# Source rows picked on TensorE: three tiles of a batch by row, or four by feature and turned back

## The diff under test

Four tiles of every batch are picked instead of three (the first batch too), so 28 are gathered. The table is split into two fp32r halves instead of three bf16 parts, without the scores. The halves become TensorE's weights and the spots of all four tiles, 512 columns of fp32r, run through: 49 x 2 products for four tiles, which leave the rows by feature. ScalarE copies them out, four f32 products with `turn_back` (identity, and beside it the source vector by head) turn them back and make the source scores, and ScalarE copies them into the ring. The spots are made and used in groups of three blocks, in four slots. TensorE's order in a batch becomes: sums of the batch before, turning back, two groups (six blocks) of picks for the next batch, scores, three groups (nine blocks), weights, the other twelve groups. The two waits of GpSimd inside a batch (`PAUSES`) go.

```diff
-    SLOTS_OF_PICKS = 2
-    PAUSES = (10, 20)
+    PICKS = 4
+    SPOT_GROUP = 3
+    SPOT_SLOTS = 4
+    SPOT_GROUPS = -(-NB // SPOT_GROUP)
+    AHEAD_OF_SCORES = 2
+    AHEAD_OF_WEIGHTS = 5
...
-        PA = 31
-        parts3 = (X[:, :, :].rearrange("p b f -> p (b f)")[:, 0:PA * 198].bitcast(bf16).rearrange("p (b t f) -> p b t f", t=SPLIT, f=SW),
-                  AR(28168, (NB - PA) * 198).bitcast(bf16).rearrange("p (b t f) -> p b t f", t=SPLIT, f=SW))
-        spots = [AR(13056 + 3136 * t, 3136).bitcast(bf16).rearrange("p (b e) -> p b e", e=P) for t in range(SLOTS_OF_PICKS)]
-        work3 = [AR(21488 + 924 * t, 924).rearrange("p (b f) -> p b f", f=SW) for t in range(2)]
...
-        PARTED = [slice(b, min(b + 7, hi)) for lo, hi in ((0, PA), (PA, NB)) for b in range(lo, hi, 7)]
...
+        XB = NB // 2
+        x_halves = nc.alloc_sbuf_tensor_at("x_halves", [P, XB, HALF, D], f32r, offset=X_at)
+        row_halves = rounded("row_halves", [P, NB - XB, HALF, D], 28168)
+        spots = rounded("spots", [P, SPOT_SLOTS * SPOT_GROUP, PICKS * P], 13056)
+        by_feature = AR(39280, PICKS * P)
+        turn_back = AR(39792, SW)
...
+        HALVED_ROWS = [slice(b, min(b + 7, hi)) for lo, hi in ((0, XB), (XB, NB)) for b in range(lo, hi, 7)]
...
-        source_in = [vec[:, 2 * t:2 * t + 2, :].bitcast(bf16) for t in range(2)]
-        block_at = shift[:, :].bitcast(bf16).rearrange("p (t e) -> p t e", t=2)
...
+        source_in = vec[:, :, :].bitcast(bf16)
+        block_at = hot_at[:, :, :].rearrange("p x e -> p (x e)")
...
-            return 3 if k >= 1 else 0
...
         def gathered(k):
-            return BT - picks(k)
+            return BT - PICKS
...
+                    n = BATCHES * j + k
+                    need(sp, "pick_hot", SPOT_GROUPS * (n - 1) + 1 if n else 0)
+                    row = 1 + BT * k + BT - PICKS
+                    sp.dma_start(source_in, list_d[row:row + PICKS, P:LW].bitcast(bf16).partition_broadcast(P))\
+                      .then_inc(s["sources_in"], 16)
+                sources(0)
                 load_chunk(0)
...
                     if k >= RING:
                         pool.wait_ge(s["seg_sums"], GPB * (n - RING + 1))
                     for i in range(gathered(k)):
                         t = BT * k + i
-                        if k >= RING and i in PAUSES:
-                            pool.wait_ge(s["pick_used"], picked_ahead(j, k - 1) + PAUSES.index(i) + 1)
                         g_.indirect_dma_start(out=ring[n % RING][:, i, :], out_offset=None, in_=table_d[j][:, :],
                                               in_offset=bass.IndirectOffsetOnAxis(ap=other[:, t:t + 1], axis=0))\
                           .then_inc(s[f"rows_in_{n % RING}"], 16)
...
-                for blk in PARTED:
-                    c_.activation(parted(blk)[:, :, 0, :], TAB[:, blk, 0:SW], ACT.Copy).then_inc(s["part_hi"], 1)
-                for c, blk in enumerate(PARTED):
-                    act.wait_ge(s["rest"], part_count(j, c + 1))
-                    c_.activation(parted(blk)[:, :, 1, :], work3[c % 2][:, 0:blk.stop - blk.start, :], ACT.Copy)\
-                      .then_inc(s["part_mid"], 1)
...
+                for blk in HALVED_ROWS:
+                    c_.activation(halves_of(blk, 0), TAB[:, blk, 0:D], ACT.Copy).then_inc(s["part_hi"], 1)
...
                 for k in range(BATCHES):
                     n = BATCHES * j + k
-                    if k == BATCHES - 1:
-                        take_sums(n - 1)
+                    act.wait_ge(s["pick_used"], SPOT_GROUPS * (n + 1))
+                    need(act, "picks_back", n)
+                    c_.activation(by_feature, PS[:, 6, :], ACT.Copy).then_inc(s["picks_copied"], 1)
+                    if k > 0:
+                        take_sums(n - 1, range(0, GPB))
+                    act.wait_ge(s["picks_back"], n + 1)
+                    c_.activation(ring[n % RING][:, BT - PICKS:BT - 1, 0:SW],
+                                  PS[:, 7, 0:3 * SW].rearrange("p (t f) -> p t f", f=SW), ACT.Copy).then_inc(s["rows_picked"], 1)
+                    c_.activation(ring[n % RING][:, BT - 1, 0:SW], PS[:, 1, P:P + SW], ACT.Copy).then_inc(s["rows_picked"], 1)
                     act.wait_ge(s[f"rows_in_{n % RING}"], 16 * rows_through(n))
-                    need(act, "rows_picked", picked_ahead(j, k + 1))
+                    act.wait_ge(s["rows_picked"], 2 * (n + 1))
                     need(act, "scores_turned", n)
                     c_.activation(lined.rearrange("p (h g) -> p g h", h=H), ring[n % RING][:, :, D:SW], ACT.Copy)\
                       .then_inc(s["scores_lined"], 1)
-                    if 0 < k < BATCHES - 1:
-                        take_sums(n - 1)
...
-            def pick_rows(j, k):
-                if k == 1:
-                    pe.wait_ge(s["parts_ready"], 3 * NMG + part_count(j, len(PARTED)))
-                for t in range(picks(k)):
-                    p = picked_ahead(j, k) + t
-                    need(pe, "rows_picked", p - 1)
-                    pe.wait_ge(s["pick_hot"], p + 1)
-                    for b in range(NB):
-                        last = t_.matmul(PS[:, 6 + p % 2, 0:SPLIT * SW], spots[p % 2][:, b, :], parts_of(b).rearrange("p t f -> p (t f)"),
-                                         start=(b == 0), stop=(b == NB - 1))
+            def pick_rows(j, k, groups):
+                n = BATCHES * j + k
+                if groups.start == 0:
+                    need(pe, "picks_copied", n)
+                    if k == 0:
+                        pe.wait_ge(s["parts_ready"], 3 * NMG + len(HALVED_ROWS) * (j + 1))
+                for u in groups:
+                    pe.wait_ge(s["pick_hot"], SPOT_GROUPS * n + u + 1)
+                    for b in range(SPOT_GROUP * u, min(SPOT_GROUP * u + SPOT_GROUP, NB)):
+                        spot = spots[:, SPOT_GROUP * ((SPOT_GROUPS * n + u) % SPOT_SLOTS) + b % SPOT_GROUP, :]
+                        for t in range(HALF):
+                            last = t_.matmul(PS[:, 6, :], half_of(b, t), spot, start=(b == 0 and t == 0),
+                                             stop=(b == NB - 1 and t == HALF - 1))
                     last.then_inc(s["pick_used"], 1)
+            def turn_picks(n):
+                pe.wait_ge(s["picks_copied"], n + 1)
+                need(pe, "rows_picked", 2 * n)
+                for t in range(PICKS):
+                    at = PS[:, 7, t * SW:(t + 1) * SW] if t < 3 else PS[:, 1, P:P + SW]
+                    last = t_.matmul(at, by_feature[:, t * P:(t + 1) * P], turn_back, start=True, stop=True)
+                last.then_inc(s["picks_back"], 1)
...
             for j in range(2):
                 if j == 1:
                     project(j)
+                pick_rows(j, 0, range(0, SPOT_GROUPS))
                 for k in range(BATCHES):
                     n = BATCHES * j + k
-                    if k == BATCHES - 1:
-                        segment_sums(n - 1)
+                    if k > 0:
+                        segment_sums(n - 1, range(0, GPB))
+                    turn_picks(n)
+                    if k + 1 < BATCHES:
+                        pick_rows(j, k + 1, range(0, AHEAD_OF_SCORES))
                     turn_scores(n)
-                    if 0 < k < BATCHES - 1:
-                        segment_sums(n - 1)
+                    if k + 1 < BATCHES:
+                        pick_rows(j, k + 1, range(AHEAD_OF_SCORES, AHEAD_OF_WEIGHTS))
                     turn_weights(n)
                     if k + 1 < BATCHES:
-                        pick_rows(j, k + 1)
-                segment_sums(BATCHES * (j + 1) - 1)
+                        pick_rows(j, k + 1, range(AHEAD_OF_WEIGHTS, SPOT_GROUPS))
+                segment_sums(BATCHES * (j + 1) - 1, range(0, GPB))
...
-            def make_hot(n, k):
-                for x in range(4):
+            def make_hot(n, k, quarters):
+                for x in quarters:
...
-            def weigh(n):
-                dve.wait_ge(s["weights_in"], n + 1)
...
-            def spot(p):
-                j, k, t = pick_list[p]
-                i = picked_to(j, k) - 1
-                source = source_in[(i + 1) % 2]
-                if t == 0:
-                    dve.wait_ge(s[f"source_in{(i + 1) % 2}"], 16 * picks(k) * (i // 2 + 1))
-                    link(v_.scalar_tensor_tensor(block_at, source[:, :, P:2 * P], node_id[:, 0:1], source[:, :, 0:P],
-                                                 ALU.is_equal, ALU.mult))
-                if t == 2:
-                    third = third_source[:, (i + 1) % 2, :]
-                    link(v_.scalar_tensor_tensor(third_at, third[:, P:2 * P], node_id[:, 0:1], third[:, 0:P],
-                                                 ALU.is_equal, ALU.mult))
-                at = block_at[:, t, :] if t < 2 else third_at
-                need(dve, "pick_used", p - 1)
-                for b in range(NB):
```

(189 more changed lines are left out.)

## The computation

```python
xw = (x @ W).reshape(n, H, FH)                      # H = 4, FH = 32
al_s = jnp.einsum('nhf,hf->nh', xw, a_src)
al_d = jnp.einsum('nhf,hf->nh', xw, a_dst)
e = jax.nn.leaky_relu(al_s[src] + al_d[dst], NEG_SLOPE)
m = jax.ops.segment_max(e, dst, num_segments=n)
ee = jnp.exp(e - m[dst])
den = jax.ops.segment_sum(ee, dst, num_segments=n)
alpha = ee / den[dst]
out = jax.ops.segment_sum(alpha[:, :, None] * xw[src], dst, num_segments=n)
```

## The kernel as it stood

| what | value |
|---|---|
| median of 3 runs | 6817.73 us (6814.52 to 6818.07) |
| the profiled execution | 6853.0 us, span 6851.2 us, mean granted clock 0.952 |
| busy over the span | PE 5975.5 (87%), PEld 4418.1 (64%), DVE 5191.0 (76%), ACT 2077.0 (30%), POOL 3202.3 (47%) |
| chain that ended last | POOL 41%, PE 24%, issue 15%, DVE 10%, DMA 7%, ACT 2% |
| busy in 4000 to 4400 us (first attention round) | PE 372.16, DVE 326.03, ACT 71.86, POOL 304.27; clock 0.98 |
| gathers of L957 | first start 2772.1, last start 6651.0; "issue" 867.4 us idle before them, PE 0.6 us |

### One profiled run, no edit

The page is one execution under the profiler, slowest core; times in us unless marked ns, Lnnn a source line. Parts: engine busy times, 40 slices in busy tenths (PEclk is TensorE's granted clock), DMA queues, the critical chain, the costliest instruction groups (busy, mean ns, idle before and its releaser), DMA issues.

```text
span 6851.2 us, 109425 instructions
## 1 busy us (share of the span) xinstructions
PE 5975.5 (87%) x37052; PEld 4418.1 (64%) x37052; DVE 5191.0 (76%) x20792; ACT 2077.0 (30%) x3332; POOL 3202.3 (47%) x3178
## 2 busy tenths in 40 slices
PE   6999989999998887599999899984489999999993
PEld 5999978788786664366666666653256666666662
DVE  7999974788884335688788788867578788888876
ACT  3555544544554443111111111112111111111121
POOL 1122100000000002777777777754777777777763
PEclk9999999999999998799999999996799999999996
DMA  4233267787889992445445455461254454554552
GB/s 150 122 138 125 122 235 267 236 268 248 281 292 235 233 197 76 105 122 133 126 127 137 119 136 133 120 153 41 70 134 128 126 135 119 137 135 124 132 141 74
DMA packets 1154444, 1050.48 MB, mean 153 GB/s; under 512 B 466163, under 2 KB 1005261, under 8 KB 1149686
## 3 DMA queue, kind: packets, MB, share of 16 engines
q1 hardware_dynamic: 1052038, 825.59, 41.5%
q0 software_dynamic: 101904, 218.78, 12.4%
HBM read 587.40 MB, written 357.02 MB: 138 GB/s over the span
## 4 chain that ended last, share of the span: by engine, by line
POOL 41%; PE 24%; issue 15%; DVE 10%; DMA 7%; ACT 2%; SPq 1%; POOLq 0%; DVEq 0%; ACTq 0%
POOL arena L957 38%; PE PS L1348 14%; DMA arena<-counts 6%; PE PS L1276 4%; DVE arena L1803 4%; DVE arena L1805 2%; PE PS L1586 2%; POOL arena L965 2%; PE PS L1573 1%; ACT turned_pieces L1085 1%; POOL segment_terms L938 1%; PE PS L1375 1%; PE PS L1632 0%; PE PS L1476 0%; DMA segment_sums<-arena 0%
## 5 line engine op out<-in xcount | busy, mean ns | idle before, releaser
L957 POOL DMA_INDIRECT arena<-table,arena x2848 | 2756.7, 968 | 868.0 <-issue 867.4
L1586 PE MATMUL PS<-X,arena 128*128 128x396 bf16 x8928 | 1554.8, 331 | 0.0
L1586 PEld LDWEIGHTS PS<-X,arena 128*128 128x128 bf16 x8928 | 866.9, 97 | 629.3 <-issue 5.0
L1348 PE MATMUL PS<-count_pieces,node_halves 128*128 128x512 f32 (+1 forms) x4704 | 1086.8, 389 | 32.0 <-ACT count_pieces L1027 15.6
L2268 DVE TENSOR_SCALAR arena<-shift 128x128 bf16<-128x128 bf16 x9408 | 1054.8, 216 | 3.3
L1348 PEld LDWEIGHTS PS<-count_pieces,node_halves 128*128 128x128 f32 x4704 | 858.7, 190 | 205.8 <-issue 19.8
L1586 PE MATMUL PS<-arena 128*128 128x396 bf16 x5184 | 920.2, 330 | 0.0
L1573 PE MATMUL PS<-arena 128*128 128x132 f32 x6272 | 870.9, 298 | 9.8 <-ACT arena L1186 6.6
L1573 PEld LDWEIGHTS PS<-arena 128*128 128x128 f32 x6272 | 809.8, 203 | 62.7 <-ACT arena L1186 19.4
L1276 PE MATMUL PS<-arena 128*128 128x49 bf16 x7936 | 804.1, 279 | 24.8 <-DVE arena L1805 22.9
L1276 PEld LDWEIGHTS PS<-arena 128*128 128x128 bf16 x7936 | 776.5, 150 | 55.6 <-issue 46.3
(11 more groups left out here) (399 smaller groups left out, 4732.7 us busy)
## 6 DMA issues: line engine op xcount, KB each, us to landing
arena<-counts SPq DMA_DIRECT2D x315, 896.0 KB, 4.8
segment_sums<-arena SPq DMA_DIRECT2D x96, 2176.0 KB
counts<-arena SPq DMA_DIRECT2D x31, 3136.0 KB, 9.4
arena<-table,arena POOLq DMA_INDIRECT x2848
arena<-score_planes SPq DMA_DIRECT2D x98, 128.0 KB
vec<-edge_rows SPq DMA_DIRECT2D x192, 64.0 KB
arena<-counts SPq DMA_DIRECT2D x21, 448.0 KB, 3.3
arena<-table SPq DMA_DIRECT2D x2, 3332.0 KB
```

The source lines that it names most:

```text
L957: g_.indirect_dma_start(out=ring[n % RING][:, i, :], out_offset=None, in_=table_d[j][:, :], in_offset=bass.IndirectOffsetOnAxis(ap=other[: ...
L1348: last = t_.matmul(PS[:, 2 + g % 2, 0:w].rearrange("p (u r) -> p u r", r=CK), X2[:, blk, t, :], PC[:, n % 3, 0:units(g), b, :], start=(blk ...
L1586: last = t_.matmul(PS[:, 6 + p % 2, 0:SPLIT * SW], spots[p % 2][:, b, :], parts_of(b).rearrange("p t f -> p (t f)"), start=(b == 0), stop= ...
```

## Timing with the edit

Change in run time: +0.45%.

| | before | after |
|---|---|---|
| median of 6 runs, us | 6815.09 (6812.72 to 6818.07) | 6845.63 (6841.81 to 6851.31) |
| ratio | | 1.0045, 95% interval 1.0032 to 1.0058 |
| gathers of the table in the two rounds | 2848 | 2744 |
| one gather with the gap behind it, profiled execution | 1.273 us | 1.325 us |

What follows compares the result with a forecast made beforehand. The prediction took the tighter TensorE and VectorE loop, about 36.1 us a batch, as the limit, a little above GpSimd's 35.6. Saving 0.7 us on each of 98 batches, about 70 us, gave 6748 us, between 6680 and 6890.

Steps and rivals of the forecast that it cites:

- 104 x 1.27 = 132 us if GpSimd stays the limit: GpSimd's gathers: 104 taken away at 1.27 us each save 132 us, which gives 6686 us if GpSimd stays the limit.
- the tighter loop of TensorE and VectorE: Batch loop: picks, sums, turning back, copies and a stall add to about 36.1 us a batch, above GpSimd's 35.6.
- The forecast of 70 us saved: Whole kernel: 0.7 us saved on each of 98 batches, about 70 us in all, giving 6748 us.
- TensorE's work: TensorE in each batch: its work falls slightly, to about 33 us, with the new picks and turning back.
- The stall for spots: TensorE after the scores are turned: runs out of spots while VectorE does other work, some 2 us idle a batch.
- A product: TensorE's picks: 98 products of 512 columns a batch at 231 ns each, 22.6 us.
- Slower: Whole kernel: slower by over 0.2%, chance 0.24; strongest way there was fp32r spots written at a slow rate.
- VectorE's part: VectorE's spots: 49 of 512 columns at about 0.33 us each, 16.2 us a batch, where 147 small ones take 16.5.
- The danger named for the other side: VectorE's fp32r spots at 350 ns for 256: about 30 us a batch, VectorE some 42 us, kernel near 7350 us.

## Review

### Why the prediction was wrong

- The main cause. The time was held by GpSimd's gathers before and after. The change took 104 of 2848 away and made each of the rest longer, from about 1.26 us to 1.325, because the new spot instructions of VectorE (512 columns, bf16 in SBUF to fp32r in SBUF) run beside them. With spots of nearly the same duration read from PSUM the kernel after the change took 6666.83 us instead of 6845.63, with the gathers at 1.257 us. With wide spots put into the kernel before, it took 7006.4 us instead of 6819.4.
- The step that failed: "104 x 1.27 = 132 us if GpSimd stays the limit". GpSimd did stay the limit, but the length of a gather was taken as a constant, though VectorE's work beside it was changed. The sum with the lengths as the runs show them is 2744 x 1.325 - 2848 x 1.26 = +47 us where -132 stood (1.26 is a gather beside the old spots, both in the kernel before with one gather fewer a batch and in the trace of before without nine gathers of 3.9 to 5.3 us; with them it had 1.273). Most of the difference to the measured +30.5 lies outside the gathers: in the traces the stretch between the two rounds went from 255.8 to 249.1 us and the one behind the last gather from 199.2 to 189.0, while the first gather starts 3.9 us later, 13 us gained in all.
- The second step that failed: that the tighter loop of TensorE and VectorE runs at about 36.1 us a batch and is the limit. The forecast of 70 us saved (6748 us) rests on it. With two gathers fewer a batch the same loop ran at 34.4 us and the kernel took 6615.01 us. TensorE's work was put at about 33 us a batch and the rest, stall and copies, at 3; with two gathers fewer it was busy 376.92 of 400 us in the middle of the first round, so 32.4 us of the 34.4, and idle for 2.0. The stall for spots was put at 2 us a batch and the trace of after has 172.8 / 98 = 1.8 us. A product was put at 231 ns and its share of the busy time is (1275.8 + 1158.7) / 9604 = 253 ns, 24.8 us a batch and not 22.6, in part because of products at half clock (see the last section); this term alone would have made the loop longer, not shorter.
- Where luck comes in: 6845.63 us lies inside the stated range of 6680 to 6890, but no term of the prediction leads there. Slower had a chance of 0.24, argued from VectorE's own time and not from the gathers.
- VectorE's part was right in size: 0.36 us a spot instruction against 0.33 forecast, 17.5 us a batch against 16.2. The danger named for the other side, spots written at half the rate, which would have given 7350 us, didn't come. The danger that came was in no row of VectorE's own: the spots were nearly as fast as forecast, and in that form they cost GpSimd.
- What the old kernel would have given by the removal alone: one gather fewer in each batch from the fourth on saved 87 us (6732.7 us), since its TensorE loop then fell behind the gathers by 0.3 us a batch. So the rebuilt picks did free TensorE's loop, and with gathers of the old length the change would have been a gain of about 2%, as the run with spots from PSUM shows.

The mechanism beneath is shown this far: the slowing goes with the spot instruction and not with VectorE being busy, TensorE's products or the loss of GpSimd's pauses, since the PSUM-fed kernel has all of these and fast gathers. That kernel also writes half the columns, at half the rate (256 in 0.340 us against 512 in 0.358), so it doesn't part the source from the doubled rate of writes. Nor is a source and a destination in SBUF enough for the whole price: the old spots had that too (128 columns of bf16, 0.11 us each), and a gather wholly under them took 0.96 us in the kernel before with one gather fewer, against 0.94 beside other work. Whether it is the width, the length of an instruction or the type written that makes the difference to 1.09 was not tested. The Trainium skill, VectorE: DVE Perf Modes, section "Mode 2×_2P — use both read ports for one tensor", says that a tensor_scalar with source and destination in SBUF can stream one tensor through both read ports at two elements a cycle, and that a PSUM source can't. The rates above agree: 0.70 ns a column from SBUF, 1.33 from PSUM. The Trainium skill, GPSIMD Engine Reference, section "8. Key points", says that GpSimd shares "its SBUF interfaces with VectorE", with contention when VectorE runs in a two-port mode. The traces agree in direction, and give the price, which that section doesn't: 1.088 us for a gather wholly under the wide spots against 0.948 beside other work. That the shared interfaces are what slows a gather is argued from this and not shown by a run.

### What to carry to other kernels

Where GpSimd's gathers set the pace, price a change of VectorE's instructions by what they do to a gather, not only by VectorE's own time: here 15% on each gather wholly under them and 5% on the average gather with its gap (1.26 to 1.325 us), more than the one gather in 29 (3.4%) that was saved. Multiply the number of the limiting instructions by their length after the change, and look in a timeline whether that length depends on what runs beside it. A test that feeds the suspected instruction from PSUM at nearly the same duration tells such contention from a lack of time in a single run. And take the length of the limiting instruction as a median too: here the mean of the one profiled execution held nine long gathers that its timed runs, 38 us shorter, can't have had in full.

### What the runs showed of the hardware

- A gather's length follows the form of the VectorE instruction beside it: 0.94 us with spots from PSUM, 0.96 under the small bf16 spots (128 columns) in the kernel before with one gather fewer (0.97 in the profiled execution of before), 1.09 under 512 columns of bf16 to fp32r, and 1.107 under bf16 to f32 in the kernel before with wide spots. The gap of 0.30 us between gathers didn't change.
- A comparison that reads 512 bf16 values and writes fp32r took 0.358 us back to back, 0.70 ns a column; 256 columns from PSUM took 0.340 us.
- The products of 512 fp32r columns took 271 ns of busy time each with weights from `x_halves` (1275.8 / 4704) and 236 ns from `row_halves` (1158.7 / 4900). The weights aren't the reason: with either, the median distance from one start to the next is 231 or 232 ns. The waits for spots and rows fall among those of `x_halves`, and some products behind a wait run at half clock (1.2 GHz). Two windows of the kernel after (busy time of PE, PEld, DVE, ACT and POOL, then the granted clock), and TensorE's instructions in them:

```profile
4041.00:4049.00 8.00, 4.47 (x13) 3.53 (x13) 3.49 (x8) 0.70 (x2) 5.92 (x7) 0.57 1.05 303
4050.00:4058.00 8.00, 8.00 (x38) 6.52 (x37) 8.00 (x19) 0.47 (x2) 6.21 (x6) 1.00 0.21 52
```

```profile
4044.53 0.47 PE L1545 MATMUL PS<-ident,arena 128*128 128x128 f32 x1 [6.11 <-ACT arena L1188]
4044.66 4.71 PE L1578 MATMUL PS<-spots,x_halves 128*128 128x512 f32 x12
...
4051.16 4.35 PE L1578 MATMUL PS<-spots,x_halves 128*128 128x512 f32 x18
```

  After 6.11 us of idling, with a granted clock of 0.57 over 4041 to 4049 us, 12 products took 4.71 us; at 1.00, 18 took 4.35. In the kernel with two gathers fewer, where the clock was 1.00 over 4000 to 4400 us and not 0.96, the products of `x_halves` took 253 ns (1191.7 / 4704) and the others still 236.
